# The parts of an expert schedule on DVE, moved from the last head sum of a step to the place between the first and second

### What does this kernel compute?

```python
h = pe[x]                                   # x: 8 x 2048 ids, pe: 1250 x 128
h = h + mlstm(layernorm(h))                 # 8 heads of 32, width 256, convolution over 4 tokens
n = layernorm(h)
probs = softmax(n @ Wr.T + br)              # 8 experts
top2_prob, top2_idx = top_k(probs, 2)
o_e = gelu(n @ W1[e] + b1[e]) @ W2[e] + b2[e]
h = h + sum over the two chosen e of prob_e * o_e
```

### What does the change do?

The call of `parts(st)` moves from inside row 3's `sum_heads`, where it stood between the scaling of the carried part (L1051) and the sum (L1057), to the place ahead of row 1's `sum_heads`, behind the placing of tokens and the probabilities. `keep_logits` stays where it was. No instruction is added or removed.

```diff
                 if ppp.exists:
                     place_tokens(ppp)
                     probabilities(ppp)
+                parts(st)
                 sum_heads(st, 1)
...
-                def between():
-                    if pp.exists:
-                        keep_logits(pp)
-                    parts(st)
-                sum_heads(st, 3, between)
+                sum_heads(st, 3, lambda: keep_logits(pp) if pp.exists else None)
                 normalise(st)
```

### What does the profiler show before the change?

How to read it: one execution, slowest core, us unless ns; L and a number is a source line. 1 busy time by engine, 2 the same in 40 slices (tenths; PEclk the granted TensorE clock), 3 DMA queues, 4 the chain that set the end, 5 groups by cost and what they waited for, 6 DMA issues and landing times. The chain is left out here.

```text
span 1782.5 us, 33885 instructions
## 1 busy us (share of the span) xinstructions
PE 1449.3 (81%) x10581; PEld 1208.2 (68%) x10581; DVE 1322.8 (74%) x4284; ACT 849.2 (48%) x2175; POOL 929.7 (52%) x882
## 2 busy tenths in 40 slices
PE   3488989998989988889999999888889999998000
PEld 1277777777777776767777877666778899897000
DVE  5268888888888888888888888888866557776222
ACT  1256556666556665555666556555524344443000
POOL 0242346655456654445665456545533027777776
PEclk8689999999999999999999999999989999999555
DMA  2532242333332333433233332332434458787432
GB/s 81 165 110 91 84 143 97 104 112 118 131 108 100 105 124 102 131 121 106 100 105 122 107 139 96 104 119 99 106 92 132 136 165 238 228 235 209 134 100 81
DMA packets 151293, 221.96 MB, mean 125 GB/s; under 512 B 23847, under 2 KB 128333, under 8 KB 147021
## 3 DMA queue, kind: packets, MB, share of 16 engines
q1 hardware_dynamic: 98317, 123.80, 20.4%
q0 software_dynamic: 30912, 76.07, 14.9%
q10 hardware_dynamic: 21888, 19.93, 3.4%
HBM read 159.24 MB, written 60.48 MB: 123 GB/s over the span
## 5 line engine op out<-in xcount | busy, mean ns | idle before, releaser
L1626 POOL TENSOR_SCALAR_AFFINE_SELECT decay<-decay 128x2048 f32<-128x2048 f32 x64 | 126.9, 2001 | 456.5 <-DMA decay<-stab_dram 456.5
L1638 POOL DMA_INDIRECT slot_in<-xn,slot_i x256 | 271.4, 1060 | 118.9 <-issue 74.0
L1481 ACT ACTIVATE decay<-decay,cols 128x128 f32<-128x128 f32 x1024 | 308.6, 387 | 37.2 <-POOL decay L1626 37.2
L1670 POOL DMA_INDIRECT expert_rows<-slot_out,out_slots x256 | 244.4, 955 | 152.1 <-issue 77.4
L738 PE MATMUL bank<-v,decay 128*128 128x132 f32 x2048 | 287.7, 288 | 15.5 <-DVE decay L1018 15.5
L738 PEld LDWEIGHTS bank<-v,decay 128*128 128x128 f32 x2048 | 260.7, 198 | 21.1 <-DVE decay L1018 18.8
L1559 ACT ACTIVATE hidden<-bank,w_now 128x256 f32<-128x256 f32 x304 | 128.0, 471 | 188.9 <-PE bank L866 141.3
L1018 DVE TENSOR_TENSOR decay<-bank,decay 128x512 f32<-128x512 f32 x256 | 164.9, 685 | 51.5 <-ACT decay L1481 49.8
L866 PE MATMUL bank<-tile_xT,w_now 128*128 128x256 f32 x608 | 159.7, 385 | 7.7 <-DVE tile_xT L1310 7.1
L873 PE MATMUL bank<-w_all,hidden 128*128 x1216 | 162.7, 277 | 2.2 <-ACT hidden L1559 2.2
L1609 POOL DMA_INDIRECT x_rows<-table_x,ids_T x132 | 125.6, 951 | 71.3 <-issue 39.9
(11 more groups left out here) (178 smaller groups left out, 2616.2 us busy)
## 6 DMA issues: line engine op xcount, KB each, us to landing
decay<-stab_dram SPq DMA_DIRECT2D x32, 2048.0 KB, 7.1
tile_rows<-slot_in SPq DMA_DIRECT2D x152, 128.0 KB
slot_out<-tile_out ACTq DMA_DIRECT2D x152, 128.0 KB
h<-h_sb SPq DMA_DIRECT2D x32, 256.0 KB, 2.5
h_again<-h SPq DMA_DIRECT2D x32, 256.0 KB, 3.7
out<-out_rows SPq DMA_DIRECT2D x32, 256.0 KB
slot_in<-xn,slot_i POOLq DMA_INDIRECT x256, 2.3
expert_rows<-slot_out,out_slots POOLq DMA_INDIRECT x256
```

The costliest lines, as they stand in the source:

```text
L1481: last = A.activation(e, e, ACT.Exp, bias=cols[st.g][:, 0, b * NH + h:b * NH + h + 1])
L1638: Q.indirect_dma_start(out=slot_in[:, :], out_offset=bass.IndirectOffsetOnAxis(ap=slot_i[st.g][:, j:j + 1], axis=0), in_=xn[st.g][:, j % G ...
L1670: Q.indirect_dma_start(out=expert_rows[st.n % AHEAD][:, j, :], out_offset=None, in_=slot_out[0:rows, :], in_offset=bass.IndirectOffsetOnAx ...
```

### What were the times without the change?

| | |
|---|---|
| median of 3 | 1783.4 us (1782.1 to 1783.61) |
| profiled execution | 1784.5 us, span 1782.5 us |
| PE busy | 1449.3 us (81%) |
| DVE busy | 1322.8 us (74%) |
| ACT busy | 849.2 us (48%) |
| POOL busy | 929.7 us (52%) |
| mask (L1626) | 64 instructions, 126.9 us |

### Faster or slower?

The edit saved 0.87% of the run time.

| | before | after |
|---|---|---|
| median of 6 | 1782.75 us (1777.75 to 1783.87) | 1766.12 us (1764.53 to 1770.35) |
| profiled execution | 1784.5 us, span 1782.5 us | 1765.0 us, span 1763.0 us |
| ratio | | 0.9913, 95% interval 0.9899 to 0.9928 |

The kernel is 16.6 us faster by the medians; the ratio stands for 15.5 us, and its interval for 12.8 to 18.0 us.

A forecast was written before the change was run, and what follows sets the result against it. Bound, where the change acts, by a loop between TensorE and DVE: the query projection needs the last head sum's bank. 27 us go, 4 to 6 us come back, net about 22 us: 1783.4 to 1761.5 us, range 1755 to 1769 us.

The forecast's parts named there:

- mechanism: DVE's part instructions run slow beside POOL's mask, delaying the last head sum and TensorE's next query projection.
- What goes: Over eight steps, TensorE's 17.9 us wait for the last head sum and 9 us of slower query projection: 27 us.
- The clock: Query projection after TensorE's 2.49 us idling takes 5.37 us, read as a lower clock after the wait.
- What comes back: The parts' own time on DVE's path, 18 instructions a batch at up to 0.17 us, twice: 4 to 6 us.
- The rival of the prediction: TensorE idles ahead of column factors, its clock falls, waits move to mask or exponentials: about 1802 us; slower: 0.02.

### Why was the prediction right in its direction, and its gain too large?

The time is 1766.12 us where 1761.5 us were forecast with a range of 1755 to 1769 us: direction and mechanism were right, and the gain was forecast too large, 22 us against 16.6 us.

**The main cause.** DVE's small instructions on SBUF operands stood beside POOL's mask and waited for it, two in most of the eight parts, each for the end of one of the mask's halves of about 2 us; the last head sum stood behind them, and TensorE's next projection behind the sum. With the parts left in their old place and only the mask shortened in those eight steps, to two of its 32 rows, the time fell by 23.9 us. With 19 copies of a part added to the changed kernel beside the whole mask it took 1823.28 us, and with the same copies between the first and second sum 1779.15 us. The old place itself costs nothing: with the short mask the first step with a part took 37.33 us there, as one without.

The Trainium skill's "SBUF — State Buffer", section "Who interferes with whom", says that a DVE instruction with two SBUF inputs contends with a GpSimd instruction that reads SBUF. The trace agrees: a two-input multiplication and a two-input subtraction took 1.72 and 1.90 us beside the mask, the one-input 128x1 instruction 0.14 us. The same section of the Trainium skill says that a DVE instruction in a two-port mode contends with GpSimd too, and that the one to issue later is blocked for the whole of the other's instruction. The blocking agrees, as the waits ended where a half of the mask ended; whether the 128x8 shift, which has one input and waited 1.86 us, ran in such a mode no trace here shows.

**What goes: held.** The prediction took away 17.9 us of TensorE's wait and 9 us of a projection at a lower clock, 27 us. The wait fell to 0.9 us, the projection's busy time by 9.8 us, and with the parts in the old place and the mask shortened the eight steps were 27.7 us shorter than before.

**The clock: held, where it counts.** The prediction read the projection's 5.37 us as a lower clock after TensorE's wait. In the windows view of the kernel before, TensorE is idle for 2.49 us ahead of the projection of step 15, and the clock that is granted then is half:

```profile
683.40:686.00 2.60, 0.11 (x2) 0.08 (x1) 2.52 (x6) 1.81 (x5) 2.60 (x2) 1.00 0.00 0
686.00:689.00 3.00, 3.00 (x4) 1.25 (x5) 2.81 (x9) 1.56 (x6) 2.19 (x4) 0.53 0.07 22
689.00:693.00 4.00, 4.00 (x10) 1.77 (x9) 3.89 (x8) 1.19 (x2) 3.09 (x4) 0.93 0.17 55
```

(Columns: stretch, its length, busy us and count of PE, PEld, DVE, ACT, POOL; then the granted clock, DMA share, GB/s.) A granted 0.53 is nearly all at the lower level, 1.2 GHz, and the projection took 5.37 us where it takes 3.65 us at 2.4 GHz. It was slow like this in five of the eight steps (5.28 to 5.46 us). It stands on the path: the step took 41.70 us where an undisturbed one takes 37.33 us, and of these 4.4 us the wait is 2.49 us and the slow projection 1.7 us.

**What comes back: the step that failed.** The parts' own time in the new place was put at 4 to 6 us and taken for all that comes back. The parts cost 3.7 us there (the eight steps with the short mask: 296.62 us in the new place, 292.89 us in the old). Another 3.8 us came back that the sum put at nothing (300.38 us with the whole mask, 296.62 us with the short one, both in the new place): the first instruction of the normalisation (`den`), on SBUF operands alone, is the next one to meet the mask. In step 18 of the changed kernel (timeline, POOL and DVE):

```profile
787.74 1.24 DVE L993 TENSOR_TENSOR state_d<-state,cols 128x1056 f32<-128x1056 f32 x1
...
798.16 3.97 POOL L1623 TENSOR_SCALAR_AFFINE_SELECT decay<-decay 128x2048 f32<-128x2048 f32 x2 [12.91 <-DMA decay<-stab_dram]
...
800.27 1.92 DVE L1072 SCALAR_TENSOR_TENSOR den<-osum 128x32 f32<-128x32 f32 x1
...
826.71 1.24 DVE L993 TENSOR_TENSOR state_d<-state,cols 128x1056 f32<-128x1056 f32 x1
```

The mask began 10.42 us after the state decay, against 8.64 us in step 14, and `den` waited for the end of its second half. The step took 38.97 us; with the mask cut it took 37.58 us. ScalarE's exponentials wait for the mask as well (1.62 us in this step), but the delay came by DVE: ScalarE was done with them and then sat idle for 1.33 us until DVE released the next activation (`xm`, L1452), and TensorE waited 1.47 us for that one; with the mask cut these two waits were 0.49 us and none. This is read from the two traces; no run separates `den` from the exponentials.

So 27.7 us went and 7.5 us came back, 20.2 us in the traces. Of the 22 us forecast, 3.8 us are missing for that wait, while the parts were 1.3 us cheaper than the 5 us taken for them and 0.7 us more went. From 20.2 us to the measured 16.6 us, 0.7 us are the rest of the kernel (the spans differ by 19.5 us) and 2.9 us the scatter of the two profiled executions about their medians; these 3.6 us have no cause in the change that a run shows. Why the mask comes late in some steps was not tried; it begins when the DMA of the decay rows has landed.

**The rival of the prediction: came in one part.** It had TensorE idle ahead of the column factors, its clock falling on the path in all eight steps, and the old waits turned into waits for the mask, 1802 us in all. The waits for the mask came, at 3.8 us. The clock did not: in step 15 the wait ahead of the column factors grew from 0.82 to 1.13 us, and the heads behind it still ran at a granted clock of 1.00. The clock does fall later in that step, to 0.72 on average from 705 to 711 us, behind a wait of 1.56 us for the gates' logarithm. The change did not bring that dip, and it costs nothing: in the kernel before, step 5, which holds no part, had it too (0.72 from 327.5 to 333.5 us) and took 37.33 us; step 13, at 1.00 throughout, took 37.32 us.

### What carries over to other kernels?

A duration far over an instruction's usual one (1860 ns where it takes 172 ns elsewhere) is a wait in disguise; look for what the neighbouring engine starts or ends at the same moment. Before such instructions are moved, look at what stands next in line for the same stretch: here the normalisation took over a part of the wait, and a copy of a part in the new place once pushed another instruction into the mask. A place whose successor waits for another engine anyway is the cheapest one if nothing contends there; without the mask the old place had 0.81 us of room, in which the last sum waits for TensorE, and the new one has none of its own.

### What did the runs show of the hardware that was not expected?

- Two POOL instructions back to back do not hold DVE for their whole 3.97 us at once: a waiting DVE instruction gets in between them, and the next one on two SBUF operands, or the 128x8 shift, then waits for the second (1.27 us and 1.86 us in step 15 of the kernel before).
- A two-input addition on a single partition (1x8) waits just as those on 128 do: 148 ns at the new place, 1.27 us beside the mask.
- The length of TensorE's wait alone doesn't tell whether its clock falls. In the kernel before, the projection took 5.37 us after a wait of 2.18 us in step 29, and 3.67 us, as at the higher clock, after 3.01 us in step 16. With copies of a part in the old place of the changed kernel it took 5.37 us after a wait of 1.97 us in step 14, and 3.67 us after 2.93 us in step 26.
